# An eight-core transformer block (feed-forward, causal attention, feed-forward): new order of the stages ahead of the heads, two rotary sums in PSUM, first queries stored and loaded in pairs

## Chip, cores and metric

The kernel runs on the 8 cores of one Trainium2 chip. Each core computes a quarter of the queries of one of the two batches; the cores do not exchange data. The metric is the device time of the slowest core in microseconds (us), the median over several executions.

## What is computed

The reference, cut to what matters. `x` is 2 x 1024 x 128 (batch, tokens, channels), all in float32, with 16 heads of 64.

```python
def ffn(x):                                  # token-shift feed-forward
    x_prev = shift(x, 1)                     # the token before, zeros ahead of the first
    xr = mu_r * x + (1 - mu_r) * x_prev
    xk = mu_k * x + (1 - mu_k) * x_prev
    return sigmoid(xr @ W_r.T) * (relu(xk @ W_k.T) ** 2 @ W_v.T)

def attn(x):
    q, k, v = heads(x @ wq.T + bq), heads(x @ wk.T + bk), heads(x @ wv.T + bv)
    q, k = rope(q, k)                        # q * cos + rotate(q) * sin
    scores = where(causal, q @ k.T, -inf) / 8
    return softmax(scores) @ v -> @ wo.T + bo

x = x + 0.5 * ffn(layernorm(x))
x = x + attn(layernorm(x))
x = x + 0.5 * ffn(layernorm(x))
```

## The kernel before

Each core holds all 1024 keys of its batch and 264 query columns (8 blocks of 33: 32 queries and the token ahead of them). The program is written by hand for each engine, with semaphores between them; nothing reorders it, so the order of the text is the order in each engine's queue. Four parts follow one another.

**Feed-forward and normalization.** The tokens are handled in three groups: 8 halo rows (group 0), tokens 0 to 511 (group 1) and tokens 512 to 1023 (group 2). For each, VectorE takes layer-norm statistics (`statistics`), GpSimd raises the variance to the power -1/2 (`norm_scale`, L384 and L387), VectorE normalizes (`normalize`, L598), TensorE transposes (L813) and multiplies, ScalarE applies relu and sigmoid, and VectorE adds the result to `X` (`update_residual`, L637 and L640) and takes the statistics of the second layer norm.

**Weights.** ScalarE rounds the projection weights (L486) and GpSimd computes what the rounding lost (`weight_rests`, L413). GpSimd also subtracts the first column from the value weights `wvo` (L405), and TensorE multiplies them with the output weights into `VO` (L864), one 128 x 128 product for each head, because tokens are weighed first and projected afterwards.

**Projections and rotation.** Tokens, weights, keys and queries are each split into a rounded part (the head) and a rest, so that three products at the reduced precision of fp32r stand for one float32 product. The second norm's output is transposed, split by ScalarE (L513, L514) and VectorE (L658, L660), and then projected for four heads (a quad `g`) at a time in three units: queries (264 columns, `UNIT_Q` = 0), keys 0 to 511, keys 512 to 1023. A unit is two fills of a PSUM bank (`project`, L894, three matmuls each), four products with the rotary tables on VectorE (`products`, L678), two additions (`rt`, L438) and two roundings on ScalarE (`round_unit`, L531), and two subtractions for the rests (L442). Additions and rests are GpSimd's, except in the unit (0, 2), `QUICK_UNIT`, where VectorE does them (`rotate_quickly`, L689 and L693). The six units of quads 0 and 1 come ahead of the heads; those of quads 2 and 3 are spread over heads 1 to 3 and 5 to 7 (`UNIT_AT`).

SyncE issues every transfer. `stack_queries(g)` waits for the query rests of a quad, stores four heads to `q_scratch` in DRAM (L320), waits for the stores, and loads them back in another layout into `QS` and `QB` (L329 to L331). `stack_keys(h)` copies the four parts of one head's keys into `KS` (L348) and two again into `KB` (L351). The order is queries of quad 0, keys 0 to 3, the residual through DRAM (L361 to L365), queries of quad 1, keys 4 to 7, and so on.

**Heads.** TensorE's loop over 16 heads runs several heads at once. In step `h` it computes `second_scores(h)` (L929, the low-order products and the shift by the row maximum), projects one unit if `UNIT_AT` says so, weighs the tokens of head h-1 (`weigh_tokens`, L966), computes `first_scores(h+1, 2)`, `(h+2, 0)` and `(h+2, 1)` (L908), transposes the maxima of head h+1 (L945, L951) and projects head h-2 out (L983). ScalarE starts the running maximum (`begin_max`, L540) and takes exponentials (L549); VectorE does the maxima (L707), their reduction (L712), the shift row (`shift_rows`, L724) and the output sums (L739). `first_scores(h, 0)` waits for the keys and queries of head h:

```python
if part == 0:
    pe.wait_ge(k_loaded[slot], 16 * 4 * (h // K_RING + 1))
    pe.wait_ge(q_loaded[h // QUAD % 2], 16 * 3 * (h // Q_RING + 1))
```

so the keys of head 3 are wanted in step 1, and those of head 4 in step 2. After head 15 the second feed-forward runs on the 264 columns alone.

## Time and profile before

| | us |
|---|---|
| runs of the kernel | 185.59, 185.67, 187.44 |
| median | 185.67 |
| the profiled execution | 186.06 |
| its span on the slowest core (core 3) | 184.3 |
| spans of the eight cores | 181.7 to 184.3 |
| busy: PE, DVE, ACT, POOL | 143.9, 124.5, 61.8, 67.6 |

The span runs from the first to the last instruction of one core. PE is TensorE, DVE is VectorE, ACT is ScalarE, POOL is GpSimd, SP is SyncE, which issues the transfers. Times in rows are us from the start of the span. PEclk is the clock granted to TensorE as a share of 2.4 GHz: 1.00 is 2.4 GHz, 0.50 is 1.2 GHz.

### The profile page before, as it was taken

The page shows a single profiled execution, that of the slowest core. Times are in us where ns is not written, and L with a number is a line of the kernel's source. Part 1 is how long each engine was busy: PE and PEld are TensorE (multiplying, and loading weights), DVE is VectorE, ACT ScalarE, POOL GpSimd, SP SyncE. Part 2 cuts the span into 40 slices and gives each one's busy share as a digit, 9 for nine tenths or more (in the row PEclk, how much of TensorE's full clock was granted, in tenths as well). Part 3 has the DMA queues.
Part 4 walks back from the last instruction along what each step waited for, and adds up shares of the span by engine and source line. Part 5 has one row for each costly group of instructions (what it writes and reads, how often), then busy time and mean ns, then how long its engine had stood idle before and what let it go on. Part 6 is the DMA issues. An engine that isn't in the chain of part 4 may idle for free.

```text
span 184.3 us, 2970 instructions; the slowest of 8 cores (181.7 to 184.3 us)
## 1 busy us (share of the span) xinstructions
PE 143.9 (78%) x981; PEld 127.4 (69%) x981; DVE 124.5 (68%) x347; ACT 61.8 (34%) x139; POOL 67.6 (37%) x81
## 2 busy tenths in 40 slices
PE   0069985129609488998999999999999999997291
PEld 0055774018407486987999999999999999986181
DVE  0779817667997785468896889987666767533402
ACT  3046324111221455042355333366243342261001
POOL 3540398413948809030948324488000000000200
PEclk9999999555985855599999999999999999999758
DMA  4999940000469995399974999957769500000001
GB/s 92 202 196 192 371 157 2 0 0 0 119 152 245 214 206 126 94 231 239 222 167 130 239 241 219 215 128 169 173 146 203 114 4 0 0 0 4 0 0 29
DMA packets 12834, 24.15 MB, mean 131 GB/s; under 512 B 2728, under 2 KB 8979, under 8 KB 12435
## 3 DMA queue, kind: packets, MB, share of 16 engines
q1 hardware_dynamic: 12819, 23.96, 55.4%
q8 instruction: 8, 0.13, 0.3%
q14 instruction: 7, 0.06, 0.1%
HBM read 8.93 MB, written 2.43 MB: 62 GB/s over the span
## 4 chain that ended last, share of the span: by engine, by line
PE 49%; DMA 14%; SPq 14%; DVE 9%; POOL 6%; issue 5%; ACT 1%; POOLq 0%; DVEq 0%
PE PS L966 18%; DMA bv<-in_bv 8%; PE PS L983 6%; SPq L348 6%; PE PS L929 6%; PE PS L908 5%; PE PS L894 4%; DMA KS<-parts_k 3%; PE PS L945 3%; SPq L351 3%; DVE rt L678 2%; POOL parts_k L405 2%; DMA q_scratch<-parts_q 2%; DVE rt L689 2%; PE PS L951 2%
## 5 line engine op out<-in xcount | busy, mean ns | idle before, releaser
L966 PE MATMUL PS<-early,XN 128*128 128x264 f32 (+7 forms) x256 | 46.4, 317 | 0.0
L707 DVE TENSOR_TENSOR early<-PS,early 128x231 f32<-128x231 f32 (+6 forms) x112 | 32.8, 293 | 12.3 <-PE PS L918 7.8
L966 PEld LDWEIGHTS PS<-early,XN 128*128 128x128 f32 x256 | 38.1, 194 | 2.0
L438 POOL TENSOR_TENSOR rt<-rt 128x512 f32<-128x512 f32 (+1 forms) x22 | 23.3, 1081 | 20.9 <-DVE rt L678 20.9
L908 PE MATMUL PS<-QS,KS 128*128 128x264 f32 (+7 forms) x128 | 27.9, 323 | 0.6 <-DMA KS<-parts_k 0.6
L549 ACT ACTIVATE early<-PS 128x496 f32<-128x496 f32 (+1 forms) x48 | 21.0, 502 | 17.0 <-PE PS L929 17.0
L678 DVE SCALAR_TENSOR_TENSOR rt<-PS,b_all,rope_k 128x512 f32<-128x512 f32 x32 | 22.2, 743 | 2.0 <-PE PS L894 1.8
L908 PEld LDWEIGHTS PS<-QS,KS 128*128 128x128 f32 x128 | 21.4, 209 | 1.6 <-DMA KS<-parts_k 0.8
L894 PE MATMUL PS<-xs,ws 128*128 128x512 f32 x48 | 17.5, 503 | 5.1 <-DVE rt L678 5.1
L442 POOL TENSOR_TENSOR parts_k<-rt,parts_k 128x512 f32<-128x512 f32 x14 | 18.0, 1304 | 7.1 <-ACT parts_k L531 7.1
L540 ACT ACTIVATE early<-PS 128x264 f32<-128x264 f32 x16 | 6.2, 390 | 38.2 <-PE PS L918 38.2
L929 PE MATMUL PS<-QB,KB 96*128 96x264 f32 (+7 forms) x128 | 18.7, 292 | 0.2 <-DVE QB L724 0.2
L813 PE MATMUL PS<-ident,XN 128*128 128x128 f32 (+2 forms) x18 | 4.5, 383 | 18.1 <-DVE XN L598 18.1
L929 PEld LDWEIGHTS PS<-QB,KB 96*128 96x128 f32 x128 | 17.3, 209 | 0.4 <-issue 0.3
L894 PEld LDWEIGHTS PS<-xs,ws 128*128 128x128 f32 x48 | 10.9, 246 | 7.8 <-DVE rt L678 5.8
L813 PEld LDWEIGHTS PS<-ident,XN 128*128 128x128 f32 (+2 forms) x18 | 2.9, 194 | 19.1 <-DVE XN L598 12.0
L457 POOL TENSOR_TENSOR var_eps<-mv,eps 88x3 f32<-88x3 f32 x1 | 0.2, 189 | 43.1 <-DVE mv L785 43.1
L712 DVE TENSOR_REDUCE neg_max<-PS 88x3 f32<-88x384 f32 x16 | 8.8, 553 | 9.2 <-PE PS L945 9.2
L983 PE MATMUL PS<-VO,Y 128*88 128x130 f32 x96 | 14.0, 283 | 0.8 <-ACT Y L556 0.5
L739 DVE SCALAR_TENSOR_TENSOR XQ<-PS,recip,XQ 88x128 f32<-88x128 f32 x48 | 13.8, 340 | 1.0 <-POOL XQ L453 0.5
L598 DVE TENSOR_SCALAR XN<-X,mv,rstd 128x128 f32<-128x128 f32 (+2 forms) x18 | 9.5, 668 | 6.6 <-POOL rstd L387 6.5
L983 PEld LDWEIGHTS PS<-VO,Y 128*88 128x88 f32 x96 | 10.9, 158 | 1.3 <-issue 0.6
(100 smaller groups left out, 200.5 us busy)
## 6 DMA issues: line engine op xcount, KB each, us to landing
KS<-parts_k SPq DMA_DIRECT2D x64, 128.0 KB, 3.0
KB<-parts_k SPq DMA_DIRECT2D x32, 128.0 KB, 2.7
q_scratch<-parts_q SPq DMA_DIRECT2D x16, 132.0 KB, 2.4
QS<-q_scratch SPq DMA_DIRECT2D x8, 264.0 KB, 4.5
rope_k<-in_rope_k SPq DMA_DIRECT2D x1, 2048.0 KB, 18.9
QB<-q_scratch SPq DMA_DIRECT2D x4, 264.0 KB, 5.2
rt<-in_w SPq DMA_DIRECT2D x1, 1024.0 KB, 7.4
rope_q<-in_rope_q SPq DMA_DIRECT2D x1, 528.0 KB, 14.7
```

The source lines that it names most:

```text
L348: sp.dma_start(KS[HALF * a:HALF * (a + 1), slot, :].bitcast(F32), parts_k[rows, g % 2, a, :]).then_inc(k_loaded[slot], 16)
L438: pool.tensor_tensor(place[:, 2 * half, :], place[:, 2 * half, :], place[:, 3 - 2 * half, :], ALU.add).then_inc(sums_ready, 1)
L442: pool.tensor_tensor(unit_parts(g, u, 2 + half), place[:, 2 * half, :], unit_parts(g, u, half), ALU.subtract).then_inc(part_rests_ready, 1)
L549: act.activation(PT[:, h % 2, PART_START[part]:PART_START[part] + n], PS[:, bank_of(h, part), 0:n], ACT.Exp).then_inc(exps_ready, 1)
L678: dve.scalar_tensor_tensor(out=rt[:, n % 2, 2 * half + k, cols], in0=PS[:, fill_bank(fill), cols], scalar=b_all[:, g, what:what + 1], in1= ...
L707: dve.tensor_tensor(place, PS[:, bank_of(h, part), start:start + cols_of(b)], place, ALU.max).then_inc(max_steps, 1)
L739: dve.scalar_tensor_tensor(out=XQ[:, t, :], in0=bank[:, t, 0:E], scalar=recip[:, h % 2, t:t + 1], in1=XQ[:, t, :], op0=ALU.mult, op1=ALU.a ...
L894: done = pe.matmul(place, weights[:, a, :], tokens[:, b, :], start=(n == 0), stop=(n == 2))
L908: pe.matmul(bank[:, start:start + cols_of(b) + extra(b)], KS[:, slot, b * P:(b + 1) * P], QS[:, h % Q_RING, b * PITCH - extra(b):], start= ...
L929: done = pe.matmul(bank[:, start:start + cols_of(b) + extra(b)], KB[:, slot, b * P:(b + 1) * P], QB[:, h % Q_RING, b * PITCH - extra(b):], ...
L966: done = pe.matmul(PS[:, Y_BANK, b * PITCH:NQ], XN[:, b, :], PT[:, h % 2, col:col + cols_of(b)], start=(b == 0), stop=(b == PARTS[2][-1][0]))
L983: done = pe.matmul(PS[0:QT, out_bank(h), t * OUT_PITCH:(t + 1) * OUT_PITCH], Y[:, h % 2, t * QT:(t + 1) * QT], VO[:, h, :], start=True, st ...
```

## The change

- **Order ahead of the heads.** In a quad the units now come as keys 0 to 511, queries, keys 512 to 1023 (`UNIT_Q` = 1). GpSimd does all four weight rests first, and the value weights in four pieces of one quad each, held back by waits for `normalized`, around the norm scale of group 2. ScalarE rounds the projection weights after the first two relus. TensorE's products of the value weights move from ahead of the second transposes to between the projections (`value_products`); the first projection is issued ahead of the last transposes. VectorE splits group 1 ahead of the last `normalize`.
- **Two rotations in PSUM.** The units (0, 1) (queries) and (0, 2) (keys 512 to 1023) of quad 0 are added by TensorE: a product with the identity for each of the four tables' products, two accumulated in one bank (`begin_sums`, `end_sums`). ScalarE rounds them from PSUM (`round_summed`) and VectorE takes the rests from PSUM (`split_summed`). `rotate_quickly` is gone. The products of unit (0, 0) go to `parts_k` in place of `rt`.
- **Queries in pairs.** Of quad 0, all four heads are stored, but heads 0 and 1 are loaded as soon as their two stores have landed, and heads 2 and 3 after the keys of head 0. The queries of quad 1 now come between the keys of heads 2 and 3; the residual's way through DRAM comes ahead of all queries.
- **Smaller parts.** The ones in `KB` are set by a transfer from a small tile in place of a VectorE memset (L623), and the maxima's rows stand behind the 64 rest rows instead of in 32 rows ahead of them; `update_residual` writes its product to PSUM; the two halves of the rotary table for the keys are loaded apart, and `wo` last; ScalarE rounds the units (1, 1) and (1, 2) after the exponentials of head 0, where before only the last unit stood there; VectorE takes the last unit's first products behind the shift row of head 0 in place of ahead of its reduction.

```diff
-UNIT_Q = 0
+UNIT_Q = 1
-QUICK_UNIT = (0, 2)
+SUMMED_UNITS = [(0, UNIT_Q), (0, 2)]
+SUM_BANKS = ((3, 4), (0, 1))
@@ SyncE
+            keep_queries_tokens()
+            sp.wait_ge(pe_rests_ready, 2)
+            for h in range(QUAD):
+                store_query(0, h, first_pair_stored if h < 2 else q_stored)
+            sp.wait_ge(first_pair_stored, 32)
+            load_queries(0, 0, 2, first_pair_loaded)
+            stack_keys(0, (0, 1, 2, 3))
+            stack_key_heads(0)
+            sp.wait_ge(q_stored, q_stores(1))
+            load_queries(0, 2, QUAD, q_loaded[0])
             for g in range(QUADS):
-                stack_queries(g)
                 for h in range(QUAD * g, QUAD * (g + 1)):
-                    stack_keys(h)
+                    if h:
+                        stack_keys(h, range(4))
+                        stack_key_heads(h)
+                    if h in (2, 2 * QUAD - 1, 3 * QUAD - 1):
+                        stack_queries(g + 1)
@@ GpSimd
+            for g in range(QUADS):
+                weight_rests(g)
             norm_scale(1, 0, GROUP_TILES[0], rows_of(1, GROUP_TILES[0][0]))
             norm_scale(1, 1, GROUP_TILES[1], rows_of(1, GROUP_TILES[1][0]))
-            weight_rests(1)
-            weight_rests(2)
+            pool.wait_ge(normalized, 5)
+            pool.wait_ge(value_weights_loaded, 48)
+            pool.tensor_copy(wv_first[:, :], wv[:, :, 0]).then_inc(value_weights_ready, 1)
+            pool.wait_ge(value_weights_ready, 1)
+            value_weights(0)
+            value_weights(1)
             norm_scale(1, 2, GROUP_TILES[2], rows_of(1, GROUP_TILES[2][0]))
-            weight_rests(3)
+            pool.wait_ge(normalized, 6)
+            value_weights(2)
+            value_weights(3)
@@ ScalarE
-            for unit in FIRST_UNITS[:-2]:
-                round_unit(*unit)
+            round_unit(0, 0)
+            round_summed(0)
+            copy_vo(0)
+            act.wait_ge(part_rests_ready, 2)
+            round_summed(1)
+            for g in range(1, QUADS):
+                copy_vo(g)
             begin_max(0)
-            round_unit(*FIRST_UNITS[-2])
+            round_unit(1, 0)
             begin_max(1)
             for h in range(H):
                 exponentials(h)
                 if h + 2 < H:
                     begin_max(h + 2)
                 if h == 0:
-                    round_unit(*FIRST_UNITS[-1])
+                    round_unit(1, UNIT_Q)
+                    round_unit(1, 2)
@@ VectorE
-            dve.memset(KB[0:AUX, :, :].bitcast(F32), 1.0).then_inc(keys_ones_set, 1)
+            split_tokens(0)
+            split_tokens(1)
+            normalize(1, 2, *group(1, 2), X, XN)
+            products(0, 0, 0)
+            split_tokens(2)
+            products(0, 0, 1)
+            products(0, UNIT_Q, 0)
+            products(0, UNIT_Q, 1)
+            products(0, 2, 0)
+            split_summed(0)
+            products(0, 2, 1)
+            split_summed(1)
@@ TensorE
+            def begin_sums(k):
+                (g, u), cols = SUMMED_UNITS[k], slice(0, unit_cols(SUMMED_UNITS[k][1]))
+                n = unit_no(g, u)
+                for a in range(2):
+                    pe.wait_ge(products_ready, 4 * n + 1 + a)
+                    pe.matmul(PS[:, SUM_BANKS[k][a], cols], ident[:, :], products_place(n)[:, a, cols],
+                              start=True, stop=False)
...
+            project(0, 2, 0)
+            begin_sums(0)
+            project(0, 2, 1)
+            end_sums(0)
+            value_products(0)
+            project(1, 0, 0)
+            begin_sums(1)
+            value_products(1)
+            end_sums(1)
+            value_products(2)
+            value_products(3)
+            project(1, 0, 1)
```

What stands in the queues at the places that matter, first SyncE's of the kernel before, from the keys of head 2 to those of head 4 (`x1_scratch` is the residual's copy in DRAM, `q_scratch` that of the queries, `KS` and `KB` are the keys' tiles):

```order
L348 DMA KS<-parts_k 32x1024 x4
L351 DMA KB<-parts_k 32x1024 x2
L348 DMA KS<-parts_k 32x1024 x4
L351 DMA KB<-parts_k 32x1024 x2
L361 DMA x1_scratch<-X 32x8x128 [waits residual_updated]
L363 DMA x1_scratch<-X 8x128
L365 DMA XQ<-x1_scratch 88x3x128 [waits x1_stored]
L320 DMA q_scratch<-parts_q 32x4x264 [waits part_rests_ready]
L320 DMA q_scratch<-parts_q 32x4x264 x3
L329 DMA QS<-q_scratch 64x4x264 [waits q_stored]
L330 DMA QS<-q_scratch 64x4x264
L331 DMA QB<-q_scratch 64x4x264
```

and of the kernel after, from the keys of head 2 to those of head 3:

```order
L384 DMA KS<-parts_k 32x1024 x4
L392 DMA KB<-parts_k 32x1024 x2
L343 DMA q_scratch<-parts_q 32x4x264 [waits part_rests_ready]
L343 DMA q_scratch<-parts_q 32x4x264 x3
L350 DMA QS<-q_scratch 64x4x264 [waits q_stored]
L351 DMA QS<-q_scratch 64x4x264
L352 DMA QB<-q_scratch 64x4x264
L384 DMA KS<-parts_k 32x1024 x4
L392 DMA KB<-parts_k 32x1024 x2
```

The keys of head 3 stood ahead of the second quad's queries and now stand behind them and behind both of their waits.

ScalarE's queue of the kernel before, from the rounding of quad 1's queries (`parts_q`) to the second head's exponentials:

```order
L531 ACTIVATE parts_q<-rt 128x264 [waits sums_ready,q_stored]
L531 ACTIVATE parts_q<-rt 128x264 [waits sums_ready]
L540 ACTIVATE early<-PS 128x264 [waits scores_ready]
L531 ACTIVATE parts_k<-rt 128x512 [waits sums_ready] x2
L540 ACTIVATE early<-PS 128x264 [waits scores_ready]
L549 ACT_TABLE_LOAD
L549 ACTIVATE early<-PS 128x496 [waits shifted] x2
L549 ACTIVATE early<-PS 128x200 [waits shifted]
L540 ACTIVATE early<-PS 128x264 [waits max_transposed,scores_ready]
L531 ACTIVATE parts_k<-rt 128x512 [waits sums_ready] x2
```

and of the kernel after, over the same stretch:

```order
L608 ACTIVATE early<-PS 128x264 [waits scores_ready]
L586 ACTIVATE parts_k<-rt 128x512 [waits sums_ready] x2
L608 ACTIVATE early<-PS 128x264 [waits scores_ready]
L617 ACT_TABLE_LOAD
L617 ACTIVATE early<-PS 128x496 [waits shifted] x2
L617 ACTIVATE early<-PS 128x200 [waits shifted]
L608 ACTIVATE early<-PS 128x264 [waits max_transposed,scores_ready]
L586 ACTIVATE parts_q<-rt 128x264 [waits sums_ready,q_stored,first_pair_stored]
L586 ACTIVATE parts_q<-rt 128x264 [waits sums_ready]
L586 ACTIVATE parts_k<-rt 128x512 [waits sums_ready] x2
```

The rounding of quad 1's queries stood ahead of the first head's maximum and now stands behind the first head's exponentials and the third `begin_max`.

## Rows read from the trace of the kernel before

**Rows 1.** The page: the span, and TensorE's granted clock in 40 slices of 4.6 us.

```profile
span 184.3 us, 2970 instructions; the slowest of 8 cores (181.7 to 184.3 us)
PEclk9999999555985855599999999999999999999758
```

**Rows 2.** Chain of waits, 34 to 86 us: start, duration, what ran.

```profile
34.38 0.29 DVE mv L593 x4
...
53.10 0.64 ACT parts_k L531
...
69.26 2.24 DMA x_scratch<-X
...
71.85 0.47 SPq L320
...
76.94 0.65 SPq L329
...
80.82 4.95 DMA KS<-parts_k
```

**Rows 3.** Timeline of PE, 55 to 97 us: start, duration, [idle before <- releaser].

```profile
55.31 4.21 PE L894 MATMUL PS<-xs,ws 128*128 128x512 f32 x9 [4.43 <-DVE rt L678]
59.32 0.75 PE L908 MATMUL PS<-QS,KS 128*128 128x264 f32 x2
...
65.93 1.89 PE L929 MATMUL PS<-QB,KB 96*128 96x264 f32 x8
...
71.84 1.90 PE L929 MATMUL PS<-QB,KB 96*128 96x264 f32 x8
...
78.18 0.50 PE L908 MATMUL PS<-QS,KS 128*128 128x264 f32 x2
...
80.59 1.06 PE L929 MATMUL PS<-QB,KB 96*128 96x264 f32 x8 [0.20 <-DVE QB L724]
...
88.49 1.07 PE L929 MATMUL PS<-QB,KB 96*128 96x264 f32 x8
...
95.53 1.07 PE L929 MATMUL PS<-QB,KB 96*128 96x264 f32 x8
```

**Rows 4.** Timelines of DVE and POOL, 8 to 32 us: normalizations, value weights.

```profile
8.06 1.11 DVE L598 TENSOR_SCALAR XN<-X,mv,rstd 128x128 f32<-128x128 f32 x4 [0.15 <-POOL rstd L387]
...
29.13 3.02 DVE L598 TENSOR_SCALAR XN<-X,mv,rstd 128x128 f32<-128x128 f32 x4 [0.92 <-POOL rstd L387]
...
21.66 3.94 POOL L405 TENSOR_TENSOR parts_k<-parts_k,wv_first 64x2048 f32<-64x2048 f32 x1
```

**Rows 5.** PE: products of the value weights, first projections, one f32 product of 264 columns.

```profile
25.92 3.89 PE L864 MATMUL PS<-parts_k 64*128 64x128 f32 x32 [0.81 <-POOL parts_k L409]
...
41.30 1.66 PE L894 MATMUL PS<-xq,ws 128*128 128x264 f32 x6 [1.90 <-issue]
...
176.18 0.88 PE PS L1036 x2
```

**Rows 6.** Groups of instructions: VectorE's products with the rotary tables.

```profile
L678 DVE SCALAR_TENSOR_TENSOR rt<-PS,b_all,rope_k 128x512 f32<-128x512 f32 x32 | 22.2, 743 | 2.0 <-PE PS L894 1.8
```

**Rows 7.** Page, transfers: KB each, median us from issue to landing.

```profile
KS<-parts_k SPq DMA_DIRECT2D x64, 128.0 KB, 3.0
```

**Rows 8.** Timelines of ACT and POOL: the maximum of head 2, query rests.

```profile
69.30 0.39 ACT L540 ACTIVATE early<-PS 128x264 f32<-128x264 f32 x1 [1.10 <-PE PS L918]
...
57.56 1.45 POOL L442 TENSOR_TENSOR parts_q<-rt,parts_q 128x264 f32<-128x264 f32 x2
```

**Rows 9.** Timeline of SP: stores of quad 2's queries, first load of them.

```profile
95.76 2.04 SPq L320 DMA_DIRECT2D q_scratch<-parts_q  x4
99.73 0.64 SPq L329 DMA_DIRECT2D QS<-q_scratch  x1
```

**Rows 10.** Windows of 1 us: stretch, PE, PEld, DVE, ACT, POOL busy, PEclk, DMA share.

```profile
46.00:47.00 1.00, 1.00 (x4) 0.76 (x4) 1.00 (x2) 0.14 (x1) 1.00 (x2) 0.65 0.00 0
...
77.00:78.00 1.00, 1.00 (x7) 1.00 (x7) 0.88 (x4) 0.00 (x0) 0.00 (x0) 0.79 0.00 0
```

More of the change, by code:

```diff
@@ L103, in pool_units @@
 def pool_units(quad, unit):
-    return unit_no(quad, unit) + 1 - ((quad, unit) > QUICK_UNIT)
+    return unit_no(quad, unit) + 1 - sum(1 for x in SUMMED_UNITS if x <= (quad, unit))
 def macaron(nc, x_in, halo_in, w_in, b_in, wv_in, wo_in, bv_in, bo_in, rope_k_in, rope_q_in, wr_t, wk_t, wv_t, mu_in,
@@ L445, in _ @@
             for unit in FIRST_UNITS:
-                if unit != QUICK_UNIT:
+                if unit not in SUMMED_UNITS:
                     rotate(*unit)
@@ L652, in _, with split_tokens @@
             update_residual(2)
-            normalize(1, 2, *group(1, 2), X, XN)
-            for g in range(3):
+            def split_tokens(g):
                 n = BLOCKS if g == 0 else CHUNK
@@ L672, in products @@
                     else:
[L673 removed]
+                        dve.wait_ge(part_rests_ready, 2 * pool_units(*divmod(n - 2, UNITS)))
                 dve.wait_ge(filled, fill + 1)
                 what = half if u == UNIT_Q else 2 + half
[L676 to L678 removed]
+                table = rope_q[:, :, :] if u == UNIT_Q else rope_k[:, :, tokens_of(u)]
```

291 lines of the change are left out of this document (172 added, 119 removed).

## The prediction, made before the changed kernel ran

> **What bounds the kernel now.** I read the page first: a span of 184.3 us, and a granted clock that is 1.00 up to slice 7, then mostly near 0.50 up to slice 17, then 1.00 until the last slices [rows 1]. So the time falls into a first part of some 80 us in which TensorE waits often, a dense loop over the heads, and a tail. Then the timeline of TensorE: a step of the loop with a keys unit takes 95.53 - 88.49 = 7.04 us [rows 3], and from `second_scores(4)` at 95.53 to the end of the span it is 184.3 - 95.53 = 88.8 us. This stretch is the same code before and after, and I keep it at 88.8. The question is when `second_scores(4)` starts.
>
> Third, the chain of waits. From 53.10 (the last rounding of the first keys) up to 85.77 it runs through SyncE's queue: keys of heads 0 to 3, the residual through DRAM (2.24 us of waiting at 69.26), stores of quad 1's queries at 71.85, their loads at 76.94, the keys of head 4, whose last transfer is issued at 80.82 and takes 4.95 us [rows 2]. Ahead of it the chain goes through the second layer norm, the first projection at 41.30 [rows 5], and VectorE's products of 0.74 us each [rows 6]. TensorE reaches the first scores at 59.32 straight from its last projections [rows 3], the row maximum of head 0 is through at 65.93, and steps 0, 1 and 2 of the loop take 5.91, 8.75 and 7.90 us [rows 3].
>
> **The change, part by part, on this core's times.**
>
> *Second layer norm.* Before, GpSimd's 3.94 us on the value weights stood ahead of the norm scales; VectorE's four normalizations of group 1 started at 29.13 and took 3.02 us, while four of the same kind at 8.06 took 1.11 [rows 4]. Now the value weights come after them, and a wait keeps GpSimd still meanwhile. I take 3.9 + 1.9 = 5.8 us off: group 1 is normalized at 26.3 and not at 32.15. As GpSimd's weight rests come ahead in their place, the lower bound of this gain is the 1.9 alone. The row shows the same operation at nearly three times its length when GpSimd works beside it [rows 4]. The Trainium skill, SBUF — State Buffer, "Who interferes with whom", says that such a VectorE operation and GpSimd share a port pair that one instruction holds to its end, so the other stands still; by that rule the 1.9 us come back, without it they would not, and the sum ends 1.9 later.
>
> Group 2's residual and statistics ended at 34.67, 2.5 us after group 1's normalization [rows 2, 4]; that work stays, and with 1 us for splitting group 1 the first projection starts at 26.3 + 3.5 = 29.8, not 41.3.
>
> *To the first keys.* VectorE then has: normalization of group 2 behind its norm scale (to about 31.3), two products (32.8), a wait for transposes and ScalarE's copy, the split of group 2 (34.3), two products: 35.8. From there TensorE is the bound. Three matmuls of a keys fill take 4.21 / 3 = 1.4 us at clock 0.50 [rows 3] and I take 0.8 at 1.00; a float32 product of 264 columns, which is what a sum adds, took 0.88 at clock 0.50 [rows 5], so 0.44 at 1.00, and for 512 columns 0.85 by the same columns per us (no such product of 512 columns stands in a row; I keep 0.4 and 1.7 as ends); 16 value products took 3.89, so a quad 0.97 [rows 5]. In order: fill 1.4, two sums 1.8, fill 1.2 (the clock returning in it), two sums 0.9, value products 1.0, fill 0.8, two sums 1.7, value products 1.0, two sums 1.7: 11.5 us, to 47.3. Rounding and rests add 1.3; the first keys can be issued at 47.9 where they were issued at 53.75.
>
> *Keys of head 1.* SyncE issues four `KS` and two `KB` of head 0, three loads of the second pair and four `KS` of head 1, one each 0.65 us (80.82 - 76.94 = 3.88 us for six, [rows 2]): the last starts at about 56 and lands 3.0 later [rows 7], at 59. `first_scores(1, 0)` stands ahead of `max_rows(0)` in TensorE's queue, so head 0 waits for it. TensorE is ready at about 58 (first scores at 53 to 54 plus the maximum). With 2 us for score, maximum and shift row, `second_scores(0)` starts at 60.9 instead of 65.93 [rows 3]: **-5.0 us**. Its ends are 59.5 and 63.
>
> *The second quad's queries, now ahead of head 3's keys.* This costs most of it. ScalarE rounds them only behind `begin_max(2)`, and that ended at 69.69, 3.8 us after `second_scores(0)` [rows 3, 8]. One rounding (0.45) and GpSimd's two rests (1.45 for two, [rows 8]) later SyncE may store: 60.9 + 5.7 = 66.6. SyncE itself has been through with head 2's keys since about 61.5 and stands still, and queued behind its wait are the loads and the keys of head 3 and all later ones. From the first store to the first load it was 76.94 - 71.85 = 5.1 us behind the residual's load, and 99.73 - 95.76 = 4.0 without [rows 2, 9]; the residual is early now, so 4.0. From the first load to the landed keys of the next head it was 85.77 - 76.94 = 8.8 [rows 2]. Head 3's keys land at 66.6 + 4.0 + 8.8 = 79.4. TensorE wants them for `first_scores(3, 0)`, which before started at 78.18, 12.25 us after `second_scores(0)` [rows 3]; now it gets there at 73 to 74.5, also with VectorE's two products (1.5) that have moved behind the first shift row. So it waits 5 to 6 us. `second_scores(2)` comes 2.4 us after that start [rows 3]: 81.8 instead of 80.59, **+1.2 us** in all up to here.
>
> *Steps 2 and 3.* Before: 95.53 - 80.59 = 14.94, with a wait for head 4's keys in it. Now step 2 has the queries unit: two fills of 264 in place of 512 columns, 2 x 3 x 248 columns, 0.6 us less at 2.4 GHz. 7.04 - 0.6 + 7.04 = 13.5, and head 4's keys, 3.9 us of issuing behind head 3's, are in time: **-1.4 us**.
>
> *Clock.* After TensorE's start at 41.30 the clock came back in the 47th us, and after that at 71.84 in the 78th [rows 3, 5, 10]: 5.2 to 5.7 us of work at 1.2 GHz. `second_scores` takes 1.90 us there and 1.07 at 2.4 GHz [rows 3], and from start to start about double. Before, the loop ran at 1.00 from the 78th us on. Now TensorE stands 5 to 6 us just ahead of head 3's keys, and after standing 4.43 us at 51 to 55 it worked at 0.50 [rows 1, 3]. I charge half of 5.2: **+2.5 us** (ends 0 and 3.5). The Trainium skill, TensorE: Matmul & The Clock Gate, "HAM oscillation — how this bites in real kernels", tells of a kernel whose matmul groups each wait for a transfer and so each start slow again; by that rule this wait is paid twice, once standing and once slow. The trace agrees at 55.31.
>
> *The rest.* The VectorE memset of `KB` and the early orders of ScalarE lie beside TensorE's feed-forward and I cost them at 0 (end: -0.5); the ones arrive by a transfer long before they are read. The residual's way through DRAM leaves the chain (2.9 us) but into the time in which SyncE now waits for the queries. `update_residual` through PSUM: 0, ends -0.1 and +0.3.
>
> Sum: +1.2 - 1.4 + 2.5 = +2.3. On the profiled execution's 186.06 that is 188.3; the median of the runs lies 0.4 below it, so **187.9 us**. Other cores had `second_scores(0)` up to 2 us earlier and the same loops; what TensorE's clock does differs among them, and the new chain leans on it more (the sums), so I expect the slowest core not to be better off.
>
> **Rivals.**
>
> *The wait is there but costs no clock.* For it: one short stop need not bring the clock down. Against it: every stop of over 4 us in the first 60 us did [rows 1, 3]. 188.3 - 2.5 - 0.4 = 185.4: no change.
>
> *The gain of the front is kept (faster).* Head 3's keys land before TensorE stands for 3 us: the loads of quad 1 meet an empty queue, as SyncE stood still before them, and take 6.9 and not 8.8 from load to keys (3.9 of issuing, [rows 2], and 3.0 of landing, [rows 7]). Then -1.9 for the keys and -2.5 for the clock: 183.5; with a front 1 us better 182.5. Against it: the loads themselves made the queue in rows 2, with 4.95 us of landing against 3.0. It decides if the keys land less than 3 us after TensorE asks.
>
> *The front gives less.* TensorE's sums all run at clock 0.50, or VectorE or GpSimd is later than I have it: 1.3 to 2.5 us more in the sums, and each us goes on to the end. 187.9 + 2.2 = 190.1. For it: some of these sums fall just where the clock was 0.50 in rows 1.
>
> **How the numbers follow.** Forecast 0.46, no clock lost 0.24, gain kept 0.18, front less 0.12. A change within 1% of 185.67, 183.8 to 187.5, is about what a measurement can't tell from none. Faster: the gain kept, and a little of the second: 0.22. Within 1%: most of the second, and the lower third of the forecast: 0.32. Slower: 0.46. The range leaves out a tenth on each side: from 182.0 (into the gain kept) to 190.6 (past the front that gives less). The forecast's own range is 186.5 to 189.5.
>
> **What would show it.** Right: the first projection near 30; `second_scores(0)` near 61; SyncE idle from about 61.5 to 66.6, released by GpSimd's rests; TensorE waiting 5 us for `KS` ahead of `first_scores(3, 0)`; `second_scores(2)` near 82 and clock 0.50 for some 5 us behind it; 88.8 us from `second_scores(4)` to the end. Wrong: no wait for `KS` at head 3 (then the second scores of head 4 come before 92), or a first second score after 64, or a loop step that is no longer 7.04.

## The result, and the profile after

The changed kernel takes **192.72 us** (median of 4 runs, 191.54 to 192.88) against 185.79 us of the kernel before beside it: ratio 1.034 [1.027, 1.041], slower. A second measurement gave 192.98 us and 1.035 [1.027, 1.042]. The forecast was 187.9 us with a range up to 190.6: the direction was right and the size was not. (Some executions are disturbed on one half of the chip; ratios leave them out, and where too few were left I give none.)

The page of the slowest core, after, against [rows 1]:

```profile
span 190.5 us, 3010 instructions; the slowest of 8 cores (185.5 to 190.5 us)
PEclk9999975589995557655999999999999999999858
```

A slice is 4.8 us. The clock is at full speed in slices 10 to 12, 43 to 57 us, where the rest of the rotations is added and the first scores come, and low from slice 13 to slice 19. Before, it was back for good in slice 18; now in slice 20. TensorE of the same core, as in [rows 3]:

```profile
27.89 1.62 PE L970 MATMUL PS<-xs,ws 128*128 128x512 f32 x3 [2.63 <-DVE xs L731]
...
45.59 1.98 PE L1096 MATMUL PS<-rt,ident 128*128 128x512 f32 x4
...
58.81 0.78 PE L987 MATMUL PS<-QS,KS 128*128 128x264 f32 x2 [0.92 <-DMA KS<-parts_k]
...
79.48 0.78 PE L987 MATMUL PS<-QS,KS 128*128 128x264 f32 x2 [4.02 <-DMA KS<-parts_k]
...
82.96 1.89 PE L1008 MATMUL PS<-QB,KB 67*128 67x264 f32 x8
...
93.19 1.07 PE L1008 MATMUL PS<-QB,KB 67*128 67x264 f32 x8
...
96.47 0.97 PE L970 MATMUL PS<-xs,ws 128*128 128x512 f32 x3 [0.28 <-DVE XQ L825]
...
100.22 0.24 PE L1030 MATMUL PS<-ident,neg_max 88*3 88x88 f32 x1 [0.62 <-DVE neg_max L800]
```

L1008 is `second_scores`: head 0 at 61.21, head 1 at 67.93, head 2 at 82.96, head 3 at 93.19, head 4 at 101.35. From there to the end it is 190.5 - 101.35 = 89.15 us, 0.35 more than before. The new stop is the one of 4.02 us at 79.48, for the keys of head 3. SyncE, ACT and POOL, as in [rows 8, 9], show its chain:

```profile
60.14 1.19 SPq L392 DMA_DIRECT2D KB<-parts_k  x2
66.82 1.76 SPq L343 DMA_DIRECT2D q_scratch<-parts_q  x4
70.49 0.64 SPq L350 DMA_DIRECT2D QS<-q_scratch  x1
...
72.47 2.45 SPq L384 DMA_DIRECT2D KS<-parts_k  x4
```

```profile
64.57 0.39 ACT L608 ACTIVATE early<-PS 128x264 f32<-128x264 f32 x1 [1.10 <-PE PS L997]
64.86 0.73 ACT L586 ACTIVATE parts_q<-rt 128x264 fp32r<-128x264 f32 x2
```

```profile
65.35 1.44 POOL L503 TENSOR_TENSOR parts_q<-rt,parts_q 128x264 f32<-128x264 f32 x2 [6.45 <-ACT parts_q L586]
```

ScalarE rounds the second quad's queries behind `begin_max(2)`, GpSimd's rests follow, and SyncE, which ended the keys of head 2 at 61.3, stands still until 66.8 with the keys of head 3 queued behind. What follows the stop (windows: stretch; PE, PEld, DVE, ACT, POOL busy; granted clock; DMA share, GB/s), to be held against [rows 10]:

```profile
75.40:79.40 4.00, 0.06 (x1) 0.00 (x0) 0.66 (x1) 0.00 (x0) 2.48 (x2) 0.76 1.07 226
79.00:80.00 1.00, 0.52 (x2) 0.50 (x2) 0.00 (x0) 0.00 (x0) 0.00 (x0) 0.50 1.06 213
...
90.00:91.00 1.00, 1.00 (x8) 0.90 (x7) 0.00 (x0) 0.05 (x1) 0.00 (x0) 0.50 1.05 209
91.00:92.00 1.00, 1.00 (x9) 0.91 (x7) 0.54 (x2) 1.00 (x3) 0.03 (x1) 0.94 1.03 229
```

The clock had just come back when the stop began, and on this core it is 0.50 (1.2 GHz) when TensorE starts again; TensorE then works almost without a gap for 11.5 us before it rises. The cores differ in this: the granted clock was 0.50 for 6.8 us on five of them, where it fell 1.1 to 1.7 us after TensorE had started again, for 10.2 us on cores 3 and 5 and for 13.6 us on core 1, where it fell within the stop (read from windows of 1 us on every core). Step 2 takes 93.19 - 82.96 = 10.23 us. Then step 3 takes 8.16 us and not 7.04, at full clock. DVE and POOL of that step:

```profile
95.56 0.86 DVE L825 SCALAR_TENSOR_TENSOR XQ<-PS,recip,XQ 88x128 f32<-88x128 f32 x3 [1.61 <-POOL XQ L514]
```

```profile
91.97 2.52 POOL L503 TENSOR_TENSOR parts_k<-rt,parts_k 128x512 f32<-128x512 f32 x2 [13.36 <-ACT parts_k L586]
94.45 1.00 POOL L514 TENSOR_TENSOR XQ<-XQ,bo 88x384 f32<-88x384 f32 x1
```

GpSimd adds the output bias into `XQ` behind the rests of the quad-2 unit that now comes first. This is a keys unit, 2.52 us for two operations of 512 columns. With `UNIT_Q` 0 a queries unit stood there, 1.45 us:

```profile
87.18 1.45 POOL L442 TENSOR_TENSOR parts_q<-rt,parts_q 128x264 f32<-128x264 f32 x2 [7.12 <-ACT parts_q L531]
88.59 1.00 POOL L453 TENSOR_TENSOR XQ<-XQ,bo 88x384 f32<-88x384 f32 x1
```

(POOL of the kernel before.) VectorE's first addition to `XQ` waits 1.61 us for the bias and everything behind it on VectorE is late, up to the row maximum.

One thing shows only on other cores. Core 7, POOL and DVE:

```profile
29.06 0.19 POOL L474 COPY wv_first<-parts_k 64x16 f32<-64x16 f32 x1 [5.68 <-DMA parts_k<-in_wo]
```

```profile
32.66 1.12 DVE L672 TENSOR_SCALAR XN<-X,mv,rstd 128x128 f32<-128x128 f32 x4 [4.69 <-POOL rstd L443]
```

The change loads `wo` behind the rotary tables, and GpSimd's wait for 48 on `value_weights_loaded` includes it. The norm scale of group 2 stands behind that wait. On core 1 the value weights start at 26.37 us, on core 7 at 29.34; `second_scores(0)` comes at 61.21 and 63.71. Core 5 is like core 7: a wait of 5.53 us for `wo`, and `second_scores(0)` at 63.32.

### The profile page after: what moved, and what is told of

Read it like the earlier page. It is cut to its first block, busy times and chain, and to the rows that moved or that the text cites. A ratio compares the mean times of both kernels' runs of the same rounds, so it can differ in the third digit from the quotient of the medians.

```text
span 190.5 us, 3010 instructions; the slowest of 8 cores (185.5 to 190.5 us)
## 1 busy us (share of the span) xinstructions
PE 157.0 (82%) x997; PEld 135.3 (71%) x997; DVE 113.8 (60%) x346; ACT 61.3 (32%) x139; POOL 63.4 (33%) x80
## 4 chain that ended last, share of the span: by engine, by line
PE 55%; DMA 16%; SPq 12%; DVE 6%; POOL 4%; issue 3%; ACT 2%; POOLq 0%; DVEq 0%
PE PS L1045 17%; DMA parts_k<-in_wo 9%; PE PS L1008 7%; PE PS L987 6%; DMA KS<-parts_k 6%; PE PS L1063 6%; PE PS L970 5%; SPq L384 4%; PE PS L1024 2%; PE PS L1087 2%; PE PS L1030 2%; PE PS L1096 2%; POOL parts_k L503 1%; PE PS L997 1%; DMA q_scratch<-parts_q 1%
## 5 line engine op out<-in xcount | busy, mean ns | idle before, releaser
L1045 PE MATMUL PS<-early,XN 128*128 128x264 f32 (+7 forms) x256 | 48.7, 327 | 0.0
L1045 PEld LDWEIGHTS PS<-early,XN 128*128 128x128 f32 x256 | 40.0, 202 | 2.2
L499 POOL TENSOR_TENSOR rt<-rt 128x512 f32<-128x512 f32 (+1 forms) x18 | 19.3, 1093 | 20.2 <-DVE rt L758 20.2
L503 POOL TENSOR_TENSOR parts_k<-rt,parts_k 128x512 f32<-128x512 f32 x12 | 15.1, 1275 | 22.9 <-ACT parts_k L586 22.9
L970 PE MATMUL PS<-xs,ws 128*128 128x512 f32 x48 | 18.9, 515 | 3.7 <-DVE xs L731 2.6
L758 DVE SCALAR_TENSOR_TENSOR rt<-PS,b_all,rope_k 128x512 f32<-128x512 f32 x28 | 19.7, 744 | 3.7 <-PE PS L970 3.7
L1008 PE MATMUL PS<-QB,KB 67*128 67x264 f32 (+7 forms) x128 | 19.6, 300 | 0.6 <-DVE QB L810 0.6
L1008 PEld LDWEIGHTS PS<-QB,KB 67*128 67x128 f32 x128 | 18.1, 217 | 0.8 <-issue 0.7
L1024 PE MATMUL PS<-ident,early 128*88 128x128 f32 x48 | 9.4, 312 | 3.1 <-DVE early L795 3.1
L997 PE MATMUL PS<-mask_bf,ident_bf 128*128 128x33 bf16 (+2 forms) x96 | 11.4, 201 | 0.0
```

Source lines behind the costliest of these rows:

```text
L499: pool.tensor_tensor(place[:, 2 * half, :], place[:, 2 * half, :], place[:, 3 - 2 * half, :], ALU.add).then_inc(sums_ready, 1)
L503: pool.tensor_tensor(unit_parts(g, u, 2 + half), place[:, 2 * half, :], unit_parts(g, u, half), ALU.subtract).then_inc(part_rests_ready, 1)
L758: dve.scalar_tensor_tensor(out=products_place(n)[:, 2 * half + k, cols], in0=PS[:, fill_bank(fill), cols], scalar=b_all[:, g, what:what + ...
L970: done = pe.matmul(place, weights[:, a, :], tokens[:, b, :], start=(n == 0), stop=(n == 2))
L997: done = pe.matmul(place, ident_bf[:, :], moving, start=False, stop=False, skip_group_check=True)
L1008: done = pe.matmul(bank[:, start:start + cols_of(b) + extra(b)], KB[:, slot, b * P:(b + 1) * P], QB[:, h % Q_RING, b * PITCH - extra(b):], ...
```

## The experiments

The places of TensorE's stages in the timelines of all eight cores. "Stop" is the wait for the keys of head 3, "to head 4" runs from the first scores behind it to `second_scores(4)`, step 3 is `second_scores(3)` to `(4)`. In e6 and e11 the stop is what is left of the wait behind twelve added products. Each ratio is to the kernel before as it was timed beside that run; the measurements were made on several chips, so differences of a us or two between times of different measurements are to be read with the ratios and their intervals.

| kernel | time, us | ratio to before, 95% | second_scores(0), 8 cores (mean) | stop | to head 4 | step 3 |
|---|---|---|---|---|---|---|
| before | 185.79 | | 63.9 to 65.9 (64.9) | none | 16.5 to 17.8 | 7.05 |
| after | 192.72 | 1.034 [1.027, 1.041] | 59.4 to 63.7 (61.3) | 3.4 to 4.0 | 19.8 to 21.9 | 8.2 to 8.3 |
| after again | 192.98 | 1.035 [1.027, 1.042] | 60.5 to 62.1 (61.1) | 3.4 to 5.0 | 19.8 to 21.3 | 8.2 to 8.3 |
| e1_queries_behind_keys3 | 186.01 | 0.995 [0.990, 1.001] | 59.8 to 65.5 (62.0) | none | 17.1 | 8.3 |
| e2_round_early | 186.82 | 0.999 [0.993, 1.004] | 60.5 to 64.8 (62.1) | 0 to 1.8 | 17.1 | 8.3 |
| e3_both | 185.44 | 0.993 [0.989, 0.997] | 59.8 to 63.3 (61.8) | none | 17.1 | 8.3 |
| b1_before_queries_early | 186.70 | 1.000 [0.995, 1.004] | 64.1 to 66.6 (65.2) | 0 to 0.8 | 16.5 | 7.05 |
| e4_bias_first | 192.42 | 1.029 [1.020, 1.039] | 59.6 to 64.3 (61.8) | 3.5 to 4.0 | 18.5 to 19.5 | 7.05 |
| e6_filled | 192.27 | not given | 60.2 to 63.7 (62.3) | 1.0 to 1.5 | 17.1 | 8.3 |
| e11_filled_bias | 188.58 | 1.006 [1.002, 1.011] | 60.1 to 63.0 (61.4) | 0.7 to 1.4 | 15.8 | 7.05 |
| e13_wo_apart | 190.45 | 1.027 [1.019, 1.035] | 56.8 to 59.7 (58.0) | 3.2 to 4.9 | 19.8 to 21.4 | 8.1 to 8.3 |
| e5_all | 183.96 | 0.987 [0.972, 1.002] | 60.1 to 63.4 (61.5) | none | 15.8 | 7.05 |
| e7_front | 183.71 | 0.984 [0.973, 0.995] | 58.1 to 62.8 (61.0) | none | 15.8 | 7.05 |
| e9_sums_on_dve | 182.77 | 0.977 [0.970, 0.984] | 58.2 to 61.2 (59.9) | none | 15.8 | 7.05 |
| e16_all_wo | 181.11 | 0.976 [0.967, 0.986] | 57.3 to 59.5 (58.8) | none | 15.8 | 7.05 |
| e14_dve_wo | 179.75 | 0.967 [0.961, 0.973] | 56.7 to 59.2 (58.0) | none | 15.8 | 7.05 |

**The place of the queries, and their late rounding.** The stop needs two things: SyncE meets the queries ahead of the keys of head 3, and ScalarE rounds them late. Each is undone alone, then both.

```
-                    if h in (2, 2 * QUAD - 1, 3 * QUAD - 1):     # e1
+                    if h in (3, 2 * QUAD - 1, 3 * QUAD - 1):
                         stack_queries(g + 1)
```
```
             round_unit(1, 0)
+            round_unit(1, UNIT_Q)        # e2; taken from behind begin_max(2)
             begin_max(1)
```

> The kernel after, with the queries of quad 1 put behind the keys of head 3 in SyncE's queue again (one index). Theory A (the 5 us stop of TensorE ahead of first_scores(3, 0) and the slow clock behind it are the price of that place): head 3's keys land near 66, no stop in step 1; head 4's keys land 4.0 + 8.8 us after the store at 66.8, near 79.6, wanted near 80; second_scores(4) at 92 to 95 and not 101.35; 184 to 187 us. Rival B (the place does not matter, what is late is something in the front or the sums): 191 to 193 us.

> The kernel after, with ScalarE's rounding of quad 1's queries put ahead of begin_max(1) in place of behind begin_max(2); SyncE's order stays. Theory A2 (the late rounding is what makes the place in SyncE's queue dear): SyncE stores right behind head 2's keys, near 61.4 in place of 66.8, head 3's keys land near 74.5, TensorE stops for less than 1 us, second_scores(4) near 94 to 96; 185 to 187 us. Rival (the place alone costs it): the stop stays over 3 us and the time at 191 to 193.

> Both edits: rounding of quad 1's queries early and its transfers behind head 3's keys. If the two are one cause, both together are hardly better than the better of the two alone: 183 to 186 us, no stop for keys at head 3 and none over 0.5 us at head 4. If they are two causes, it is better than each alone by over 2 us. If the gain ahead of the heads (second_scores(0) 4.7 us earlier than before) is then kept in full, 181.

Either edit alone takes away 5.9 to 6.7 us, both together 7.3: one chain, cut at one place or the other. The stop of e2, up to 1.8 us, is longer than the 1 us that I expected, but even on the core with 1.8 us the clock stayed at 1.00 and the way to head 4 at 17.1 us. TensorE of e1, slowest core:

```profile
65.48 1.89 PE L1008 MATMUL PS<-QB,KB 67*128 67x264 f32 x8 [0.64 <-DVE QB L810]
...
81.92 1.06 PE L1008 MATMUL PS<-QB,KB 67*128 67x264 f32 x8 [0.21 <-DVE QB L810]
...
96.61 1.07 PE L1008 MATMUL PS<-QB,KB 67*128 67x264 f32 x8
```

Head 2's second scores take 1.06 us where they took 1.89. The same place given to the kernel before costs nothing, as its queries are rounded early there:

> The kernel before, with one part of the change alone: in SyncE's queue the queries of quad 1 come between the keys of heads 2 and 3 (the residual behind head 3's keys). In the kernel before, quad 1's query rests are ready at 59, so SyncE finds them done. Theory A2 (only together with the late rounding is this place dear): stores near 65, head 3's keys land near 77.7, wanted at 78.2; no stop over 1 us, 185 to 188 us like the kernel before. Rival (the place alone costs it): a stop of over 2 us ahead of first_scores(3, 0), 189 us or more.

**The clock and the bias.** e6 puts twelve products, which are overwritten, into the stop; e4 moves GpSimd's bias addition ahead of `rotate` of the late unit; e11 does both.

```
                 if h == 1:
+                    pe.wait_ge(exps_ready, score_no(3, 0) - SCORE_BANKS + 1)
+                    for _ in range(FILLERS):
+                        pe.matmul(PS[:, bank_of(3, 0), :], ws[:, 0, 0, 0:P], xs[:, 0, 0:CHUNK], start=True, stop=True)
```

e4 moves one line of GpSimd's queue for the late unit (2, 0):

```
-                if h - 1 in UNIT_AT:
+                if h != 2 and h - 1 in UNIT_AT:
                     rotate(*UNIT_AT[h - 1])
...
                                        ALU.add).then_inc(xq_ready, 1)
+                    rotate(*UNIT_AT[h - 1])
```

> The kernel after, with 12 more matmuls of 512 columns on TensorE ahead of first_scores(3, 0), into the bank that it clears next; their results are overwritten. The keys land no earlier. Theory C (behind the stop the slow clock costs twice what I charged, about 5 us from head 3's keys to second_scores(4)): the granted clock is 1.00 from the keys' landing on, second_scores(4) comes near 96.5 and not 101.35, 187 to 189 us. Rival (the time behind the stop is lost to waits on VectorE and GpSimd, not to the clock): second_scores(4) stays near 101 and the time at 192 or more.

> The kernel after, with GpSimd's addition of the output bias to XQ (wanted by the first output sums in step 3) moved ahead of the rests of unit (2, 0), which now is a keys unit of 2.5 us where a queries unit of 1.45 stood before. Theory D (step 3 takes 8.3 us in place of 7.04 because VectorE's first output sums wait for that addition, and TensorE for VectorE): step 3 takes 7.0 to 7.3 us, no wait for XQ, 1 to 1.3 us less than the kernel after: 190.5 to 192 us. Rival (it waits for something else behind it, as the reduction of the maxima): step 3 stays over 8 us.

> The changed kernel with its stop for the keys of head 3 left in place, and two things taken out of what follows it: twelve extra matmuls of 512 columns ahead of first_scores of head 3 (overwritten, so the result's arithmetic is the same) keep TensorE at work through the stop, and the first GpSimd addition of XQ's bias for step 3 stands ahead of the late rotation. Theory (the miss in size is the clock, 4.8 us where 2.5 were expected, and the bias chain of step 3, 1.2 us): from the matmuls of the keys of head 3 to second_scores(4) 15.8 us instead of 19.8 to 21.9, step 3 takes 7.05 us, TensorE's granted clock stays at 1.00 from 77 us on, the time is 186 to 188.5 us. Rival (one of the two hides the other, or what is saved is given back at the next wait): 17 us or more, time above 189.5 us.

e6, TensorE on core 1 and a window of it:

```profile
77.55 3.08 PE L1146 MATMUL PS<-xs,ws 128*128 128x512 f32 x12
81.83 0.49 PE L988 MATMUL PS<-QS,KS 128*128 128x264 f32 x2 [1.20 <-DMA KS<-parts_k]
84.23 1.06 PE L1009 MATMUL PS<-QB,KB 67*128 67x264 f32 x8 [0.21 <-DVE QB L811]
```

```profile
82.00:84.00 2.00, 1.97 (x19) 1.71 (x19) 1.20 (x3) 0.78 (x2) 0.00 (x0) 1.00 1.06 227
```

With the clock held, the way from the keys to head 4 is 17.1 us on every core, where the changed kernel took 19.8 to 21.9: the clock costs 2.7 to 2.9 us on five cores, 3.7 on cores 3 and 5 and 4.8 on core 1. The time of e6 has no ratio and is not read. e4 gave step 3 its 7.05 us but next to no time: the gain of 1.25 us shows in "to head 4" (19.2 on the mean, after 20.3), and its front was 0.5 us later on the mean and 0.6 on the slowest core. In time that is 0.3 us of the medians, where I expected 1 to 1.3: a miss. e11 removes both and keeps the stop:

```profile
80.82 0.49 PE L989 MATMUL PS<-QS,KS 128*128 128x264 f32 x2 [0.92 <-DMA KS<-parts_k]
...
83.22 1.06 PE L1010 MATMUL PS<-QB,KB 67*128 67x264 f32 x8 [0.21 <-DVE QB L812]
...
89.59 1.07 PE L1010 MATMUL PS<-QB,KB 67*128 67x264 f32 x8
...
96.64 1.07 PE L1010 MATMUL PS<-QB,KB 67*128 67x264 f32 x8
```

15.8 us on each of the eight cores, as expected; the time, 188.58 us, is just past the upper end of what I expected. 21.87 - 15.82 = 6.05 us on core 1 were clock (4.80) and bias (1.25).

**All three edits.** e5 puts e1, e2 and e4 together:

> The kernel after with three edits: quad 1's queries rounded early, their transfers behind head 3's keys, and the bias added first. If the three causes are separate this is 1 to 1.3 us under the first two together (185.44): near 184.2 us, step 3 at 7.1 us.

It came out at 183.96 us, with step 3 at 7.05.

**The front.** I tried three things before I saw the fourth. e7 loads the second pair of queries behind the keys of head 1 and moves four value products behind the last sum. e9 adds the rotations on VectorE in SBUF. e8 and e10 put more overwritten products around the maxima of heads 0 and 1 and around the first projection.

> The three edits, and the loads of the second pair of queries behind the keys of head 1, and one quad of value products taken from between the sums to behind them. Theory E (head 0 waits for the keys of head 1, which stand behind those loads, and the keys for TensorE's sums): keys are issued 1.1 us earlier and head 1's keys land 2 to 3 us earlier, the stop of TensorE for them (0.9 us) is gone, second_scores(0) 1.5 to 2 us earlier than with the three edits alone; 182.5 to 183.5 us. Rival (the maximum of head 0 is what ends last there): second_scores(0) 1 us earlier or less.

> The three edits (queries rounded early, their transfers behind head 3's keys, bias first), and the change's other named part taken back: VectorE adds the two units in SBUF, TensorE adds nothing. If TensorE's sums are what ends last ahead of the first keys (7 us of its work on the chain), this comes out 0 to 1.5 us earlier in second_scores(0), VectorE adding some 4 us of additions beside GpSimd in their place: 182.5 to 184 us against 183.96. Rival (the sums in PSUM are what brings the gain of the front): second_scores(0) 2 us later or more, 186 us.

> The kernel before this one in the list, with 16 more matmuls of 512 columns on TensorE in its stops around the maxima of heads 0 and 1, into banks that are cleared next; results overwritten. Theory C2 (steps 0 and 1 run at half clock only because of these stops): granted clock 1.00 through steps 0 and 1, step 1 near 7 us in place of 9.3 to 9.9, second_scores(2) 2.5 to 3.5 us earlier; 179.5 to 181 us. Rival (the clock falls all the same, or transfers are then late): steps 0 and 1 keep their length or TensorE stops for keys, 183 us or more.

> The filled kernel (181.84 us) with three more float32 matmuls of 512 columns on TensorE around the first projection, results overwritten. Theory (the 5 us by which the cores differ in second_scores(0) come from TensorE's clock during its sums): clock 1.00 from 32 us or earlier on, second_scores(0) on all cores within 1.5 us and at 58 to 60; 178.5 to 180.5 us. Rival (the fillers run at half clock and delay the first projections): second_scores(0) at 61 or later, 181 to 183 us.

e7 took away the stop for the keys of head 1 and gained only 0.5 us on the mean, so its rival holds: TensorE now waits 1.2 to 1.9 us for VectorE's shift row of head 0, which follows the maximum, instead (PE, core 5):

```profile
62.83 0.56 PE L1010 MATMUL PS<-QB,KB 67*128 67x264 f32 x1 [1.92 <-DVE QB L812]
```

e9 gained 1.6 us on the mean against e5, 0.6 of which goes with an earlier start of the value weights, which the edit does not touch. The first two of its sums are dear (DVE, core 1) and yet it is better:

```profile
39.03 2.67 DVE L777 TENSOR_TENSOR rt<-rt 128x264 f32<-128x264 f32 x2
...
45.06 1.29 DVE L777 TENSOR_TENSOR rt<-rt 128x512 f32<-128x512 f32 x2
```

e8 (181.84 us, 0.971 [0.956, 0.986]) brought step 1, which takes 9.4 to 10.0 us in e7, down to 6.75 us, and `second_scores(2)` 2.6 us forward on the mean; its time is just above what I expected. e10 (182.55 us, 0.968 [0.955, 0.982]) was to align the cores, and did not: `second_scores(0)` still came at 58.2 to 64.1. That sent me back to what differs among them, and to `wo`:

```
-            sp.dma_start(wo, wo_in).then_inc(value_weights_loaded, 16)
+            sp.dma_start(wo, wo_in).then_inc(output_weights_loaded, 16)
...
-            pool.wait_ge(value_weights_loaded, 48)
+            pool.wait_ge(value_weights_loaded, 32)
...
                 if g == 0:
+                    pe.wait_ge(output_weights_loaded, 16)
                     pe.wait_ge(value_weights_ready, 2 + QUADS)
```

> The changed kernel, in which GpSimd's work on the value weights waits for wv and bv alone; wo has a semaphore of its own, for which TensorE waits ahead of its value products. In the changed kernel GpSimd stood still for the load of wo (5.8 us on one core) with the norm scale of group 2 behind it, and began the value weights at 25.9 to 29.3 us; TensorE's second_scores(0) came 33.1 to 34.8 us after that on each core. Theory (this wait makes the spread of the front over the cores and costs the slowest core some 3 us): the value weights start at 24.6 to 25.5 us on all cores, group 2 is normalized from 28.5 us, second_scores(0) comes at 58.5 to 60.5 us on all cores, and the time is 189 to 191 us. Rival (something else spreads the cores, or the value weights now slow VectorE's residual and statistics of group 2): second_scores(0) still spreads over 3 us or more, time 192 us or above.

> The kernel with the three edits (loads of the second quad's queries behind the keys of head 3, its rounding ahead of begin_max(1), bias ahead of the late rotation), sums in PSUM, and wo apart. Theory: second_scores(0) at 58.5 to 60.5 us on all cores instead of 60.1 to 63.4, no stop for the keys of head 3, time 180.5 to 182 us. Rival: as for e13_wo_apart, time 183.5 us or more.

> As e16_all_wo, with the sums of the two rotations on VectorE in SBUF instead of TensorE in PSUM. It tells what the sums in PSUM cost once the spread from wo is gone: in e9_sums_on_dve the mean of second_scores(0) was 1.6 us earlier than with the sums in PSUM, 0.6 us of which goes with an earlier start of the value weights. Theory: second_scores(0) 1.0 us earlier than in e16_all_wo, at 57.3 to 59.3 us, time 179.3 to 181.3 us. Rival (the sums cost nothing): equal to e16_all_wo within 0.3 us.

In e13 GpSimd waits for the normalization alone (POOL, slowest core):

```profile
25.66 0.20 POOL L475 COPY wv_first<-parts_k 64x16 f32<-64x16 f32 x1 [1.21 <-DVE XN L673]
25.93 2.03 POOL L463 TENSOR_TENSOR parts_k<-parts_k,wv_first 64x512 f32<-64x512 f32 x2
```

The value weights start at 24.2 to 25.9 us on the eight cores, 2.4 earlier on the mean, and `second_scores(0)` is 3.4 us earlier on the mean and 4.0 on the slowest core. That is 0.9 us more than the wait explains, and why stays open. The wait was a large part of what spread the cores, but not all of it: `second_scores(0)` still spreads over 2.9 us, after 4.3. The median fell by 2.3 us, and by the ratios (1.027 after 1.034, with intervals that overlap) by some 1.3: the stop for the keys of head 3 stayed and the clock with it. With the other edits more of the front goes through to the end: 2.85 us of the medians from e5 to e16, 3.0 from e9 to e14. No pair is clear of the noise by its intervals alone, as e5's is wide and e9's overlaps e14's; what speaks for the gain is that time and front move the same way in all three. e14 against e16, timed side by side, is 1.4 us of the medians and 0.7 on the mean front: the sums in PSUM cost some 1 us against VectorE's, again with intervals that overlap, and no run shows a gain from them.

**The fastest versions.** e12 is e9 with e7's loads and e8's products; e15 is e12 with `wo` apart.

> The best version: the kernel with the three edits and the sums of the rotations on VectorE, and besides the loads of the second pair of queries behind the keys of head 1, and sixteen extra matmuls around the maxima of heads 0 and 1. Theory: the fillers keep the clock at 1.00 in step 1 (6.75 us instead of 9.3 to 9.9) and the rest follows: second_scores(2) some 3 us earlier than without them, time 179.5 to 181 us. Rival (keys of head 2 or 3 are late once step 1 is short): a stop of 1 us or more before second_scores(2), time 181.5 to 183 us.

> The version with everything: e12_best with wo apart. Theory: the slowest core's second_scores(0) 2 us earlier, and with the fillers second_scores(2) at 71 to 73 us on all cores, time 177.5 to 179.5 us. Rival (the keys of head 3 or 4 are now late, as on two cores of e12_best where a stop of 2.1 us brought the clock down): stops of 2 us or more and the clock at 0.50 behind them on several cores, time 180.5 us or more.

e12: 182.17 us, 0.964 [0.954, 0.974]; `second_scores(2)` at 74.1 on the mean, 2.2 us ahead of e9. e15: 181.14 us (176.45 to 182.84), no ratio, so inconclusive; `second_scores(2)` at 70.3 to 72.5. Both times are above what I expected. In both profiles a stop is back, now for the keys of head 4: 0.3 to 2.3 us on five cores of e12, 0.2 to 2.4 on seven of e15. On the three cores where it was 2.1 us or longer (two of e12, one of e15) the clock fell too (e12, core 2, PE, and windows):

```profile
80.19 0.70 PE L999 MATMUL PS<-QS,KS 128*128 128x264 f32 x2 [2.10 <-DMA KS<-parts_k]
```

```profile
78.00:80.00 2.00, 0.09 (x1) 0.00 (x0) 0.38 (x1) 0.00 (x0) 0.00 (x0) 1.00 1.06 240
80.00:82.00 2.00, 1.81 (x11) 1.70 (x11) 0.31 (x1) 0.99 (x3) 0.00 (x0) 0.57 1.03 219
```

The transfers run without a pause there (share 1.06), so a front that is faster still would meet keys that come no sooner; no run tests it further. The lowest median that has a ratio is e14's: 179.75 us (179.04 to 180.22), 0.967 [0.961, 0.973].

## Why the prediction was right in its direction and wrong in its size

**Right: the second layer norm.** Group 1 is normalized from 23.44 us on in 1.11 us, not 3.02. With the port rule of the Trainium skill (SBUF — State Buffer, "Who interferes with whom"), by which the 1.9 us come back once GpSimd is still, the trace agrees: GpSimd stands still from 23.4 to 26.1 us (DVE of core 1).

```profile
23.44 1.11 DVE L672 TENSOR_SCALAR XN<-X,mv,rstd 128x128 f32<-128x128 f32 x4 [0.59 <-POOL rstd L443]
```

**Right on core 1, in part by luck: the chain to the first keys.** The first keys were issued at 48.2 (47.9 predicted), head 1's keys came at 58.8 (59), `second_scores(0)` at 61.21 (60.9). On the way there errors offset each other. The first projection started at 27.89, 1.9 us ahead of the 29.8 forecast. TensorE then reached the stretch in which it is the bound at 35.3, only 0.5 ahead of 35.8, and the stretch took 12.3 us and not 11.5, as the four pairs of sums took 1.96, 1.17, 1.88 and 1.98 us where I had 1.8, 0.9, 1.7 and 1.7. And 47.3 + 1.3 is 48.6, not the 47.9 that I wrote.

**Right: the queries ahead of head 3's keys.** First store at 66.8 (66.6), keys at 79.5 (79.4); TensorE stood 4.0 us (5 to 6), as it got there at 75.5 rather than at 73 to 74.5. e1 and e2 show the cause, b1 that the place without the late rounding costs nothing.

**Wrong in size: "Clock. I charge half of 5.2: +2.5 us (ends 0 and 3.5)".** It was 4.8 us on core 1, past the end that I allowed, and 3.7 on two others; on the remaining five it was 2.7 to 2.9, close to the term. Halving is sound, as second scores that take 1.07 us at 1.00 take 1.89 at 0.50; the 5.2 is the error. I had two rows in which the clock came back after 5.2 and 5.7 us of work, and took them for the most that it could be. On core 1 it was 11.5. The second of these rows could have warned me: the low spell that ended in the 78th us [rows 10] had begun in the 64th and lasted 13 us, with short stops in it, and I counted it from 71.84 only (windows of the kernel before, core 3):

```profile
63.00:64.00 1.00, 0.82 (x7) 0.72 (x7) 1.00 (x3) 0.00 (x0) 0.93 (x1) 0.89 0.91 217
64.00:65.00 1.00, 0.10 (x4) 0.05 (x2) 0.90 (x2) 0.90 (x2) 0.00 (x0) 0.50 0.88 197
```

A wait paid once standing and once slow is what e6 and e11 show, by what they take away. With the mechanism that the Trainium skill tells of (TensorE: Matmul & The Clock Gate, "HAM oscillation — how this bites in real kernels") the traces agree. Miss: +2.3 us.

**Wrong: "7.04 - 0.6 + 7.04 = 13.5", its second 7.04.** Step 3 took 8.16 on core 1 and 8.3 on the others. I took 0.6 us off for the queries unit that comes into step 2 and did not follow the keys unit that goes in its place to GpSimd, where the bias waits behind it. e4, e5 and e11 show 7.05 with the bias ahead. Miss: +1.2 us (1.25 with the clock held). The prediction had named a step that is no longer 7.04 as a sign against it, but gave it no term and no bound.

**The sum on core 1.** From the keys of head 3 to head 4 I had 2.4 + 13.5 + 2.5 = 18.4; it was 21.87. So 3.5 us, of which 2.3 are the clock and 1.2 the bias; 0.1 for the keys, 0.35 behind `second_scores(4)`, and 0.4 outside the span (192.65 - 190.5 = 2.15, was 1.76) make the 4.35 us between 188.3 and the profiled 192.65. e11 removes the bias and the whole of the clock, also the 2.5 us that I had charged. Had only these two terms been wrong, it would stand at 187.9 - 2.5 = 185.4; its ratio of 1.0064, times 185.67, is 186.9 (186.0 to 187.7 by the interval). The 1.5 us between them is neither clock nor bias. It belongs mostly to a third miss, the front of the slower cores, which core 1 of the changed kernel hides.

**Wrong: one core for eight.** "I expect the slowest core not to be better off" carried no number. The front was 4.7 us earlier on core 1 against core 3 of before, but only 2.2 from slowest to slowest (63.71 against 65.93) and 3.6 on the mean. The load of `wo` made much of the difference: the prediction has no term for it, and it had become the last thing that GpSimd's wait waits for. It hardly enters the 4.35 us, since core 1 had a short wait. But cores 5 and 7 end within 0.6 us of core 1, with spans of 190.4 and 189.9 us, by another mix: their keys of head 3 came at 81.16 and 81.68, 1.8 and 2.3 us behind the 79.4 forecast, and their ways to head 4 took 20.8 and 19.8 us. With core 1's clock as forecast the longest span would have been 0.1 us shorter. In the profile of e11 too the latest keys came 1.6 us behind the forecast (80.96). e13, where the wait for `wo` is gone, is faster by 2.3 us of the medians.

**The rivals.** "The wait is there but costs no clock" is wrong for every core: each lost 2.7 us or more. "The gain of the front is kept" fails at its condition: from the first load to the landed keys it was 70.49 to 79.48, 9.0 us and not 6.9. "The front gives less" is right for the cores that wait for `wo`, by up to 2.8 us: GpSimd is later than I had it, because of a load that the rival does not name. Its time of 190.1 is short of the measured one, because the clock and the bias come on top.

## What to carry to other kernels

A stop just ahead of a dense loop is to be priced at its own length plus the slow work behind it, with the far end of that open: two rows of the clock's return are no upper bound, and one core's is not that of the others. When units of different size change places, follow each one to every engine that handles it, and see what small operation waits behind it there. When a load is moved later, look at every wait whose count includes it, and read the kernel on all cores, as one of them hides what another pays.
